# A perceiver layer with experts: products back to token order by halves of the last result, gathers signalled by halves, output on two queues

### Which function is being tuned?

```python
x = x + xattn(layernorm(x), ctx)            # cross attention
x = x + attn(layernorm(x))                  # retention with gate
# experts, on xf = layernorm(x), N = 1024 tokens, cap = 256 slots for each of 8 experts
topv, topi = top_k(softmax(xf @ gate_w.T), 2); gates = topv / sum(topv)
disp[slot of (token, choice)] += xf[token]              # only where the slot is below cap
h  = relu(einsum('ecd,ehd->ech', disp, fc1_w) + fc1_b)  # 512 -> 2048
eo = einsum('ech,ehd->ecd', h, fc2_w) + fc2_b           # 2048 -> 512
x = x + sum over both choices of gates * eo[slot]
```

### What does the change do?

In the last expert, `combine(0)` and `combine(1)` are cut into pieces, which VectorE runs in the stretches of chunks 1, 2 and 3 and between the steps of the result's two halves; the gathers signal four semaphores instead of two, each for four tiles. `eo_lo` of each half is made right after that half of the result. The products back to token order run for seven tiles on the first half, then for the seven on the second half, and then both for the eighth tile. The odd tiles of the output are issued from ScalarE's stream. (The list of semaphore names, which gains `got2` and `got3`, is left out.)

```diff
@@ -1717,7 +1717,7 @@
             "t_in0", "t_in1", "n_in0", "n_in1", "b1_in", "b2_in", "de_in", "de_tp", "de_hi", "de_lo",
             "t_hi", "t_lo", "n_hi", "n_lo", "fc1", "relu", "h_hi", "h_lo", "fc2", "eo", "eo_out",
             "slot_in", "xn_hi", "xn_lo", "picked", "first", "first_hi", "first_lo", "got_zero",
-            "taken", "taken_psum", "taken_t", "got0", "got1", "half", "most", "last_hi", "last_lo", "back",
+            "taken", "taken_psum", "taken_t", "got0", "got1", "got2", "got3", "half", "most", "last_hi", "last_lo", "back",
             "sum", "out", "fc2_half"]
         sem = semaphores(nc, "e_", names)
         block = ctx.enter_context(nc.Block())
@@ -1786,7 +1786,7 @@
             with sp.Fori(1, EXPERTS - 1) as e:
                 step(e, False)
             step(EXPERTS - 1, True)
-            for i in range(TILES):
+            for i in range(0, TILES, 2):
                 sp.wait_ge(sem["sum"], i + 1)
                 sp.dma_start(t["out"][:, i, :], X[:, i, :]).then_inc(sem["out"], 16)
             sp.wait_ge(sem["out"], 16 * TILES)
@@ -1815,7 +1815,8 @@
                     pool.indirect_dma_start(
                         out=got[k][:, i, :], out_offset=None, in_=s["eo_d"],
                         in_offset=bass.IndirectOffsetOnAxis(ap=to_slot[:, n:n + 1], axis=0),
-                        bounds_check=SLOTS - CAP - 1, oob_is_err=False).then_inc(sem[f"got{k}"], 16)
+                        bounds_check=SLOTS - CAP - 1, oob_is_err=False)\
+                        .then_inc(sem[f"got{n // (TILES // 2)}"], 16)
 
         @block.scalar
         def _(act):
@@ -1892,6 +1893,10 @@
             for a in range(CAP_TILES):
                 act.wait_ge(sem["eo"], CAP_TILES * (EXPERTS - 1) + a + 1)
                 act.activation(eo_hi[:, a, :], eo[:, a, :], ACT.Copy).then_inc(sem["last_hi"], 1)
+            for i in range(1, TILES, 2):
+                act.wait_ge(sem["sum"], i + 1)
+                act.dma_start(t["out"][:, i, :], X[:, i, :]).then_inc(sem["out"], 16)
+            act.wait_ge(sem["out"], 16 * TILES)
 
         @block.vector
         def _(dve):
@@ -1992,6 +1997,14 @@
                         dve.wait_ge(sem["fc2"], HCHUNKS * (e + 1))
                     dve.scalar_tensor_tensor(out=eo[:, a, :], in0=bank[4 + a][:, :], scalar=1 / W_SCALE,
                                              in1=b2, op0=ALU.mult, op1=ALU.add).then_inc(sem["eo"], 1)
+                    if isinstance(e, int) and e == EXPERTS - 1:
+                        combine(1, (6 + a,))
+                        last_low(a)
+
+            def last_low(a):
+                dve.wait_ge(sem["last_hi"], a + 1)
+                dve.tensor_tensor(eo_lo[:, a, :], eo[:, a, :], eo_hi[:, a, :], ALU.subtract)\
+                   .then_inc(sem["last_lo"], 1)
 
             def slot(e, c):
                 if c % HCHUNKS == 0 and (not isinstance(e, int) or e + c // HCHUNKS > 0):
@@ -2003,7 +2016,7 @@
                 if c == 2 and (not isinstance(e, int) or e < EXPERTS - 1):
                     next_de_low(e)
                 if isinstance(e, int) and e == EXPERTS - 1 and c == 2:
-                    combine(0)
+                    combine(0, range(TILES // 2, TILES))
                 if within(e, c + 1):
                     u = HCHUNKS * e + c + 1
                     par = (c + 1) % 2
@@ -2016,8 +2029,12 @@
                     choices()
                 if isinstance(e, int) and e == 0 and c == 1:
                     take()
+                if isinstance(e, int) and e == EXPERTS - 1 and c == 1:
+                    combine(0, range(TILES // 2))
+                if isinstance(e, int) and e == EXPERTS - 1 and c == 2:
+                    combine(1, range(TILES // 2))
                 if isinstance(e, int) and e == EXPERTS - 1 and c == 3:
-                    combine(1)
+                    combine(1, (4, 5))
             def take():
 
                 dve.wait_ge(sem["scattered"], 16 * PICKS)
@@ -2026,10 +2043,10 @@
                     dve.tensor_scalar(taken[:, i, :], slot_no, last_slot[:, i:i + 1], None, ALU.is_equal)\
                        .then_inc(sem["taken"], 1)
 
-            def combine(k):
-
-                dve.wait_ge(sem[f"got{k}"], 16 * TILES)
-                for i in range(TILES):
+            def combine(k, tiles):
+
+                dve.wait_ge(sem[f"got{2 * k + tiles[0] // (TILES // 2)}"], 16 * TILES // 2)
+                for i in tiles:
                     if k:
                         dve.wait_ge(sem["half"], i + 1)
                     dve.scalar_tensor_tensor(out=X[:, i, :], in0=got[k][:, i, :], scalar=weight[:, k, i:i + 1],
@@ -2041,10 +2058,6 @@
                 dve.tensor_copy(de_lo[:, k, :], bank[4 + k][:, 0:CAP]).then_inc(sem["first_lo"], 1)
             steps(dve, slot)
 
-            for a in range(CAP_TILES):
-                dve.wait_ge(sem["last_hi"], a + 1)
-                dve.tensor_tensor(eo_lo[:, a, :], eo[:, a, :], eo_hi[:, a, :], ALU.subtract)\
-                   .then_inc(sem["last_lo"], 1)
             for i in range(TILES):
                 dve.wait_ge(sem["back"], i + 1)
                 dve.wait_ge(sem["most"], i + 1)
@@ -2140,15 +2153,23 @@
             steps(pe, slot)
 
             pe.wait_ge(sem["taken_t"], 2 * CAP_TILES)
-            for i in range(TILES):
-                for a in range(CAP_TILES):
-                    if i == 0:
-                        pe.wait_ge(sem["last_lo"], a + 1)
-                    who = taken_t[:, a, i * P:(i + 1) * P]
-                    pe.matmul(bank[BACK_BANK[i]][:, :], who, eo_hi[:, a, :], start=(a == 0), stop=False)
-                    last = pe.matmul(bank[BACK_BANK[i]][:, :], who, eo_lo[:, a, :], start=False,
-                                     stop=(a == CAP_TILES - 1))
-                last.then_inc(sem["back"], 1)
+
+            def back(i, a):
+
+                who = taken_t[:, a, i * P:(i + 1) * P]
+                pe.matmul(bank[BACK_BANK[i]][:, :], who, eo_hi[:, a, :], start=(a == 0), stop=False)
+                last = pe.matmul(bank[BACK_BANK[i]][:, :], who, eo_lo[:, a, :], start=False,
+                                 stop=(a == CAP_TILES - 1))
+                if a == CAP_TILES - 1:
+                    last.then_inc(sem["back"], 1)
+            pe.wait_ge(sem["last_lo"], 1)
+            for i in range(TILES - 1):
+                back(i, 0)
+            pe.wait_ge(sem["last_lo"], CAP_TILES)
+            for i in range(TILES - 1):
+                back(i, 1)
+            back(TILES - 1, 0)
+            back(TILES - 1, 1)
 
 
 # ---- launch: one core; the host only lays arrays out, and adds constants of the shapes ----
```

### Where does the old version spend its time?

How to read it: one execution, slowest core, us unless ns; L and a number is a source line. 1 busy time by engine, 2 the same in 40 slices (tenths; PEclk the granted TensorE clock), 3 DMA queues, 4 the chain that set the end, 5 groups by cost and what they waited for, 6 DMA issues and landing times. The chain is left out here.

```text
span 1290.4 us, 21682 instructions
## 1 busy us (share of the span) xinstructions
PE 1231.5 (95%) x7526; PEld 653.0 (51%) x7526; DVE 953.4 (74%) x2026; ACT 678.6 (53%) x1421; POOL 227.8 (18%) x352
## 2 busy tenths in 40 slices
PE   7889999999999999999999999997499999999998
PEld 3434444444444444444444444443377666666664
DVE  6588777777778878787977588997786666666667
ACT  4655544544444545344445463433476666666661
POOL 2221122112211212121222100110640000000032
PEclk9999999999999999999999999998699999999999
DMA  7186878766666746474646342200676566656653
GB/s 263 58 210 158 220 201 208 196 156 148 153 147 141 155 113 173 106 180 95 160 121 157 98 90 66 66 1 1 228 277 242 195 246 249 232 193 246 243 202 120
DMA packets 183658, 210.17 MB, mean 163 GB/s; under 512 B 144632, under 2 KB 145144, under 8 KB 174625
## 3 DMA queue, kind: packets, MB, share of 16 engines
q1 hardware_dynamic: 157264, 121.33, 34.1%
q0 software_dynamic: 26320, 87.91, 22.4%
HBM read 162.72 MB, written 14.16 MB: 137 GB/s over the span
## 5 line engine op out<-in xcount | busy, mean ns | idle before, releaser
L72 PE MATMUL bank<-arena_sb 128*128 128x512 f16 (+2 forms) x1840 | 635.2, 346 | 14.3 <-DVE arena_sb L836 7.9
L73 PE MATMUL bank<-arena_sb 128*128 128x512 f16 (+2 forms) x1840 | 634.9, 346 | 0.0
L74 PE MATMUL bank<-arena_sb 128*128 128x512 f16 (+2 forms) x1840 | 634.7, 346 | 0.0
L72 PEld LDWEIGHTS bank<-arena_sb 128*128 128x128 f16 x1840 | 180.2, 98 | 177.1 <-DVE arena_sb L836 9.1
L74 PEld LDWEIGHTS bank<-arena_sb 128*128 128x128 f16 x1840 | 180.2, 98 | 157.2 <-issue 0.8
L73 PEld LDWEIGHTS bank<-arena_sb 128*128 128x128 f16 x1840 | 180.3, 98 | 154.9 <-issue 0.8
L763 ACT ACTIVATE arena_sb<-arena_sb 128x1 f32<-128x1 f32 x128 | 26.0, 203 | 361.0 <-DVE arena_sb L1237 361.0
L1974 DVE SCALAR_TENSOR_TENSOR arena_sb<-arena_sb 128x512 f16<-128x512 f32 x256 | 158.0, 685 | 16.8 <-ACT arena_sb L1833 10.1
L454 POOL DMA_DIRECT2D arena_sb<-ctx_t x128 | 68.9, 539 | 553.4 <-DVE arena_sb L836 537.4
L1202 DVE SCALAR_TENSOR_TENSOR XN_sb<-XN_sb,arena_sb,bank 128x512 f32<-128x512 f32 x128 | 95.3, 745 | 72.2 <-PE bank L74 71.5
L1229 DVE TENSOR_REDUCE arena_sb<-bank 128x1 f32<-128x512 f32 x128 | 87.7, 685 | 39.1 <-PE bank L74 39.0
(11 more groups left out here) (235 smaller groups left out, 1239.7 us busy)
## 6 DMA issues: line engine op xcount, KB each, us to landing
arena_sb<-fc SPq DMA_DIRECT2D x64, 1024.0 KB, 5.1
arena_sb<-ctx_t POOLq DMA_DIRECT2D x128, 256.0 KB, 4.0
arena_sb<-ctx_n POOLq DMA_DIRECT2D x128, 256.0 KB, 4.2
arena_sb<-w POOLq DMA_DIRECT2D x5, 1024.0 KB, 8.2
disp<-arena_sb SPq DMA_DIRECT2D x16, 256.0 KB, 4.7
arena_sb<-disp SPq DMA_DIRECT2D x7, 512.0 KB, 5.7
expert_out<-arena_sb SPq DMA_DIRECT2D x7, 512.0 KB, 3.3
arena_sb<-arena_sb SPq DMA_TRANSPOSE x128, 3.1
```

Source lines behind the costliest of these rows:

```text
L72: pe.matmul(out, left_hi, right_hi, start=first, stop=False)
L73: pe.matmul(out, left_hi, right_lo, start=False, stop=False)
L74: return pe.matmul(out, left_lo, right_hi, start=False, stop=last)
```

### What were the times without the change?

| what | value |
|---|---|
| median of 3 runs | 1292.73 us |
| the profiled execution's own time | 1292.18 us |
| its span | 1290.4 us |
| granted TensorE clock, mean | 0.983 |
| PE busy | 1231.5 us, 95% |
| DVE busy | 953.4 us, 74% |
| ACT busy | 678.6 us, 53% |
| POOL busy | 227.8 us, 18% |
| last product of `fc2` issued | 1275.17 us |
| last sum ends | 1287.87 us |

### Faster or slower?

The kernel needs nearly the same time, 0.2% less.

The kernel with the change takes 1289.14 us (median of 22 runs, 1285.8 to 1290.99), the kernel before in the same session 1291.28 us (22 runs, 1288.05 to 1293.8). The ratio is 0.998, with a 95% interval of 0.9973 to 0.9988: 2.6 us of 1291, between 1.5 and 3.5; the medians differ by 2.14 us. Single runs of one kernel lie up to 6 us apart here and up to 9 us apart in the experiments.

A forecast was written before the change was run, and what follows sets the result against it. The end was bound by TensorE's 2.77 us idle gap and slow-clock products back; with VectorE setting the pace, sums end 3.4 us earlier, less 0.1 to 0.5 for outputs, net 3.2: 1292.7 becomes 1289.5 us, range 1287.8 to 1291.3.

The forecast's parts named there:

- the first low part: At the last expert's end: the low part of the result's first half is there at about 1275.0, before TensorE runs dry.
- The closing sums: VectorE's sums after the products back: VectorE sets the pace, 0.67 us a tile, ending at 1284.5 against 1287.87.
- The outputs, now issued closer together: Output DMAs at the end: eight in 5.4 us instead of 7.2 may give back 0.1 to 0.5 us.
- The feared late gathers of the first choice: Before the last chunk: gathers some 7 us later run TensorE dry, lose about 5 us, time 1295; slower 0.04.
- The sum: Whole kernel: a net gain of 3.2 us takes 1292.7 to 1289.5.
- the size of what was taken away: At the kernel's end: last closing sum 3.4 us earlier, net 3.2 us after the outputs give some back.

### Why was the prediction right, and where its size was off?

**Main cause.** The change gains because the first half of the last expert's result is ready for TensorE before TensorE runs out of expert products. TensorE starts the products back 0.22 us after the issue of the last expert product instead of 3.16, keeps its full clock, and lets VectorE run its closing sums back to back. Only the two parts together do that. With VectorE's new order but the products tile by tile the kernel took 1291.22 us, ratio 1.0013 (1.0002 to 1.0024), so no gain; with the order by halves but VectorE's old order it took 1293.79 us, ratio 1.0008 (0.9988 to 1.0028), and its last sum ended 13.21 us after the last expert product, against 12.70 before and 9.23 with the whole change.

That the idle gap is what puts the clock at risk is borne out by all traces: in the five executions in which TensorE had no gap, three of them with the order by halves and two with useless products in the gap, the granted clock stayed at 1.00 through the products back, and in the five with a gap it fell in four.

**What was forecast, and held.** The forecast was that the first low part would be there about 0.2 us before the last expert product's issue; it was there 0.01 us after that, and TensorE, whose next product was due 0.22 us after it, did not stop. The margin is only 0.21 us, and an execution of a kernel with the same order on VectorE in which the gathers came 0.85 us late would have left 0.06. The closing sums were forecast to end at 1284.5, that is 9.33 us after the last expert product; it was 9.23. Their pace was forecast as VectorE's 0.67 us a tile; eight took 5.36 us. The outputs, now issued closer together, were to give back 0.1 to 0.5 us; the end now lies 2.73 us behind the last sum instead of 2.53, so 0.2. In the two profiled executions the stretch gained 3.27 us, where 3.2 was forecast. The feared late gathers of the first choice did not occur.

**What was luck.** The forecast time, 1289.5 us, lies 0.36 us from the measured 1289.14, and that is nearer than the forecast of the gain was. The sum took 3.2 us from 1292.7, the median of three runs of the kernel before; over 22 runs that median is 1291.28, so the start was 1.4 us too high. The gain came out at 2.14 us by the medians, so its forecast was 1.1 us too large. The two errors cancelled.

**The step that failed** is the size of what was taken away, 3.4 us on the last closing sum and 3.2 in all. The prediction read one trace, in which TensorE's products back began 3.16 us after the last expert product and ten of them ran at a granted clock of 0.54, and took both as the kernel's. They were partly that execution's:

- The low clock is not certain. A tile-by-tile version with the same idle gap of 2.26 us kept its clock in one execution and lost it in another, and that alone moved the last sum by 1.69 us. In the five executions with a gap of 2.0 to 2.8 us it fell in four. The Trainium skill, "TensorE: Matmul & The Clock Gate", Part 1, says that the clock's activity window is free-running and that one kernel therefore shows different numbers of slow products at its start from run to run. These two executions agree with it in so far as they show such a difference, behind a gap near the end: no slow product in one and nine in the other. By an estimate from four falls in five the clock was worth 0.8 x 1.69 = 1.35 us, not 1.69.
- The late start was partly a late gather. With the kernel before and nothing changed but a second output queue, the combination waited 0.28 us for the gathers instead of 1.13, and the products back began 2.37 us after the last expert product instead of 3.16. In three of four executions with VectorE's old order the gathers were that early. Counted from that execution, the end moved from 14.54 to 11.96 us, so by 2.6 and not by 3.3.
- Some 0.2 us were given back outside the span. The time of a run minus its span was 1.8 us (median) with the kernel before, also with the order by halves alone, with two queues alone and with useless products in the gap. It was 1.94 to 2.07 us (medians) with every kernel that had the change's VectorE order and semaphores, the one with a single output queue too, so the second queue is not the cause. In three of the 22 runs of the whole change it was 3.2 to 4.3 us. The cause was not tried.

The gathers and the share outside the span bring 3.27 down to about 2.4, and the clock's chance to about 2.0, against a measured difference of the medians of 2.14 us and a ratio of 0.998 (2.6 us, interval 1.5 to 3.5). With single runs of one kernel 6 us and more apart the timing cannot separate these terms; that the first two act on the timed runs rests on the traces.

**Where the 3.27 us of the two profiled executions lie.** From before to VectorE's order with tile-by-tile products, both at the low clock, the end moves from 15.23 to 14.65: 0.58 us, which is the late gather, since an execution of before with early gathers ended at 14.54 already. Keeping the clock: 14.65 to 12.97, 1.68 us. The order by halves at a full clock: 12.97 to 11.96, 1.01 us, of which 1.27 is gained on the sums and 0.26 given back behind them. Each of these terms is the difference of two single executions.

**The clock is the larger part by the traces:** 1.68 of the 3.27 us. Thirteen products with no use, put into the idle gap of the kernel before, brought it to 1289.74 us, ratio 0.9985 (0.9971 to 0.9999), without any change of order. The interval is too wide to say from times alone how much of the whole change's gain that is.

**The two queues are not a part of the gain.** The whole change with all outputs on SyncE's queue took 1289.33 us, ratio 0.9982 (0.9969 to 0.9995), and an undisturbed execution of it ended 11.95 us after the last expert product, against 11.96 with two. An issue took 0.33 us and a sum came every 0.66 there. The Trainium skill, "DMA: Bandwidth & Descriptors", section "Issuing engines are not separate DMA queues", says that several issuing engines save only the time of issuing; these traces agree.

### What carries over to other kernels?

When TensorE waits at a seam between two phases, look for the part of the next phase that can run on half of the operand, and move every other job of the preparing engine ahead of it: either move alone brought nothing here. Such work ahead also hides a late transfer: in an execution in which VectorE waited 0.85 us for the gathers, the first low part was still there 0.06 us before TensorE would have run dry, while in the old order a wait of 1.13 us cost the end 0.7 us. Price the idle gap with the low clock behind it, but as a term that may not come in each execution, and look at a second trace before a wait on a DMA or a low clock goes into a sum at full size. Fillers in the gap are a cheap test of how much of the price is the clock's, and must be cut to the shortest gap, not to the one seen.

### What did the runs show of the hardware?

- An idle gap of only 1.99 us was followed by a granted clock of 0.53 in the stretch behind it. In the four executions in which the clock fell, nine or ten products of 512 columns were slowed, seven of them issued every 0.43 us instead of 0.22. In three of the four the first two or three products behind the gap still ran at the full clock.
- One kernel with a gap of 2.26 us lost the clock in one execution and, with the same gap, kept it in another. The difference was 1.69 us on the last sum.
- With sums every 0.66 us the eight outputs of 256 KB, 2.1 MB in all, moved as fast as they were issued, 397 GB/s by that pace, and landing rose only from 2.1 to 2.2 us.
- Most of GpSimd's gather instructions took 1.01 us, others up to 2.05. In one execution of the old order one that took 1.50 among the last eight went with a last gather sent off 0.57 us later against TensorE's work.
- One DMA issue on SyncE's queue took 1603 ns instead of 338, and moved the end by 1.65 us; it did not come again in the next profiled execution.
